# Router logits from the shared gate's third piece, another split of the experts' gate and up, and a new order of the token stage

## The edit

The router's 16 columns are laid beside the shared gate's third piece, which now makes 96 gate columns and the logits in one set of 128 columns; ScalarE copies the logits to spare rows and TensorE turns them by four transposes a block. The rows that go into the slots are normalised but no longer modulated; the modulation is done after the experts' rows are turned, by ScalarE on the way out of PSUM, in place of a VectorE copy. The shared term's base (rows times scale and gate) is made and added to x by GpSimd instead of VectorE; its shift enters the down projection as one more row. The first two pieces of the shared network and its down projection run one round later, and the tail's order is new. An expert's gate and up columns are laid out in one array of 704: two pieces in pairs as before, one piece that holds 64 up and 64 gate columns, and one of 64 columns (32 up, 32 gate) for which the two halves of the slots run in two column strips of TensorE.

```diff
+    PIECES_UP = [("whole", 0, 0), ("whole", 1, 0), ("mixed", 2, 0), ("split", 2, None), ("whole", 0, 1), ("whole", 1, 1), ("mixed", 2, 1)]
+    NU = len(PIECES_UP)
+    HALF_DONE = 4
...
         def up_expert(e, s, first, end):
...
             for n in range(first, end):
-                i, half = units[n]
-                at, width = FM[i]
+                kind, i, half = PIECES_UP[n]
+                bank = (s + n) % 2
                 if begun(e) or n >= 2:
-                    pe.wait_ge(hid_made, 2 * nm * e + n - 1)
-                for ps, w in ((ps_g, w_gate), (ps_u, w_up)):
+                    pe.wait_ge(hid_made, NU * e + n - 1)
+                if kind == "whole":
+                    for ps, at in ((ps_g, 2 * i * P), (ps_u, 2 * i * P + P)):
+                        for k in range(KC):
+                            last = pe.matmul(ps[:, bank, 0:HALF], w_up[:, s, k, at:at + P],
+                                             inT[:, s, k, half * HALF:half * HALF + HALF], start=k == 0, stop=k == KC - 1)
+                elif kind == "mixed":
                     for k in range(KC):
-                        last = pe.matmul(ps[0:width, n % 2, 0:HALF], w[:, s, k, at:at + width],
+                        last = pe.matmul(ps_g[:, bank, 0:HALF], w_up[:, s, k, 4 * P:5 * P],
                                          inT[:, s, k, half * HALF:half * HALF + HALF], start=k == 0, stop=k == KC - 1)
+                else:
+                    for k in range(KC):
+                        for slots in range(2):
+                            last = pe.matmul(ps_g[64 * slots:64 * slots + 64, bank, 0:HALF], w_up[:, s, k, 5 * P:5 * P + 64],
+                                             inT[:, s, k, slots * HALF:slots * HALF + HALF], start=k == 0, stop=k == KC - 1,
+                                             tile_position=(0, 64 * slots))
                 last.then_inc(gu_done, 1)
...
-        def make_logits(b):
-            pe.wait_ge(turn_taken[1], turns.through("final", b))
+        def turn_logits(b):
+            pe.wait_ge(logits_kept, b + 1)
             for c in range(2):
                 pe.wait_ge(out_taken[c], outs.before("logits", b))
                 for t in range(2):
-                    at = b * BT + (2 * c + t) * P
-                    for k in range(KC):
-                        last = pe.matmul(ps_out[:, c, t * E_:t * E_ + E_], m.h_even[:, k, at:at + P], m.router[:, k, 0:E_],
-                                         start=k == 0, stop=k == KC - 1)
+                    at = (2 * c + t) * P
+                    last = pe.transpose(ps_out[:, c, t * E_:t * E_ + E_], narrow[96:96 + E_, at:at + P], m.ident[96:96 + E_, 96:96 + E_],
+                                        tile_position=(96, 0))
                 last.then_inc(out_made[c], 1)
...
         def open_up(b, i):
...
+            if i == 2:
+                if b:
+                    act.wait_ge(out_made[1], outs.through("logits", b - 1))
+                act.activation(narrow[96:96 + E_], ps_turn[96:96 + E_, 0], ACT.Copy).then_inc(logits_kept, 1)
             act.activation(silu[0:width], ps_turn[0:width, 0], ACT.Sigmoid).then_inc(opened, 1)
...
+        def take_rows(e, s, i):
+            c0, c1 = PAIRS[i]
+            act.wait_ge(rows_turned, NP * e + i + 1)
+            for k in range(KC):
+                last = act.activation(inT[:, s, k, c0 * P:c1 * P].rearrange("p (c n) -> p c n", n=P),
+                                      ps_turn[:, (s + i) % 2, 0:(c1 - c0) * D].rearrange("p (c k n) -> p k c n", k=KC, n=P)[:, k],
+                                      ACT.Identity, bias=m.mod_cols[:, 1, 2, k:k + 1], scale=m.mod_cols[:, 1, 3, k:k + 1])
+            last.then_inc(rows_taken, 1)
...
         def step(e, s):
-            for n, (i, half) in enumerate(units):
-                width = FM[i][1]
-                act.wait_ge(gu_done, 2 * nm * e + n + 1)
-                act.activation(silu_e[0:width, n % 2], ps_g[0:width, n % 2, 0:HALF], ACT.Silu).then_inc(silued, 1)
+            for n, (kind, i, half) in enumerate(PIECES_UP):
+                bank = (s + n) % 2
+                if n == NU - 1 and not ended(e):
+                    take_rows(e + 1, 1 - s, 0)
+                act.wait_ge(gu_done, NU * e + n + 1)
+                if kind == "whole":
+                    act.activation(silu_e[:, bank], ps_g[:, bank, 0:HALF], ACT.Silu).then_inc(silued, 1)
+                elif kind == "mixed":
+                    act.activation(silu_e[0:64, bank], ps_g[64:128, bank, 0:HALF], ACT.Silu).then_inc(silued, 1)
+                else:
+                    act.activation(silu_e[0:32, bank], ps_g[32:64, bank, 0:HALF], ACT.Silu)
+                    act.activation(silu_e[64:96, bank], ps_g[96:128, bank, 0:HALF], ACT.Silu).then_inc(silued, 1)
...
         def add_shared(b):
...
-            dve.tensor_tensor(base, rows_of(b), m.gates[:, 1, 1:2].to_broadcast([P, TT, D]), ALU.mult).then_inc(based, 1)
...
-            dve.tensor_tensor(x_of(b), base, x_of(b), ALU.add).then_inc(x_out, 1)
...
         def rows_final(b):
             pool.wait_ge(ln_e.normed, b + 1)
-            pool.tensor_tensor(rows_of(b), xn_e, over_tiles(m.mod_rows[:, 3]), ALU.mult).then_inc(erow_scaled, 1)
-            pool.wait_ge(erow_scaled, b + 1)
-            pool.tensor_tensor(rows_of(b), rows_of(b), over_tiles(m.mod_rows[:, 2]), ALU.add).then_inc(erow, 1)
+            pool.tensor_tensor(base, rows_of(b), over_tiles(m.mod_rows[:, 3]), ALU.mult).then_inc(based, 1)
+            pool.wait_ge(based, b + 1)
+            pool.tensor_tensor(x_of(b), base, x_of(b), ALU.add).then_inc(erow, 1)
```

The end of TensorE's order, as far as the last blocks go:

```diff
         turn_final(7)
-        make_logits(7)
-        up(6, 2)
+        up(7, 2)
+        turn_logits(7)
+        up(6, 1)
         down(6)
-        count(7)
         up(7, 0)
         up(7, 1)
-        up(7, 2)
+        count(7)
         down(7)
```

More of the change, by code:

```diff
@@ L153, in place_weights @@
     m.spread = a.take(KC, P)
-    m.router = a.take(KC, 32)
-    m.s_gate, m.s_up = a.take(KC, FF), a.take(KC, FF)
+    m.s_gate, m.s_up = a.take(KC, FF + 32), a.take(KC, FF)
     m.s_down = a.take(len(FM), D)
@@ L1231, in tokens_programs @@
     HALF = CAP // 2
+    LAST_ROWS = FM[2][1] + 1
     FAR = float(4 * E_ * CAP)
@@ L1237, in tokens_programs @@
     nm = len(FM)
-    units = [(i, half) for half in range(2) for i in range(nm)]
+    PIECES_UP = [("whole", 0, 0), ("whole", 1, 0), ("mixed", 2, 0), ("split", 2, None), ("whole", 0, 1), ("whole", 1, 1), ("mixed", 2, 1)]
+    NU = len(PIECES_UP)
+    HALF_DONE = 4
     turns = Uses("attn0 attended0 attn1 attn2 mixed0 attended1",
-                 "up14 final5 up24 mixed7 up05 up15 final6 up25 up06 up16 final7 up26 up07 up17 up27",
-                 attn=0, up1=5, final=4, attended=1, up2=5, mixed=2, up0=4)
+                 "up13 final5 up25 mixed7 up04 up14 final6 up05 up26 up15 up06 final7 up27 up16 up07 up17",
+                 attn=0, up1=6, final=4, attended=1, up2=4, mixed=2, up0=5)
     outs = Uses("attend0 attend1 gate0 value0 attend2",
-                 "gate7 value7 count4 logits5 delta6 down4 count5 logits6 delta7 down5 count6 logits7 down6 count7 down7",
-                 gate=2, value=2, count=5, logits=4, delta=3, down=5, attend=0)
+                 "gate7 value7 count4 down3 delta6 logits5 down4 count5 logits6 delta7 down5 count6 logits7 down6 count7 down7",
+                 gate=2, value=2, count=5, down=6, delta=3, logits=4, attend=0)
+    ups = [call for call in turns.order if call[0].startswith("up")]
     banks = Uses("keys0",
@@ L1253, in tokens_programs @@
     attnT = a.take(KC, BT)
-    xn_c, xn_d, xn_e = a.take(TT, D), a.take(TT, D), a.take(TT, D)
+    xn_c, xn_d, base = a.take(TT, D), a.take(TT, D), a.take(TT, D)
     h_odd = a.take(KC, BT)
@@ L1262, in tokens_programs @@
     a = Carver(m.arena, m.odd_at)
-    w_gate, w_up = a.take(2, KC, FF), a.take(2, KC, FF)
+    w_up = a.take(2, KC, 2 * FF)
     rows_in = a.take(2, CT, HW)
@@ L1377, in load_up @@
         def load_up(e, s):
-            for dst, name in ((w_gate, "L1_ffn_w_gate"), (w_up, "L1_ffn_w_up")):
-                sp.dma_start(dst[:, s], expert(m.ins[name], e).rearrange("a (k p) n -> p (a k) n", p=P)).then_inc(w_in[s], 16)
+            sp.dma_start(w_up[:, s], expert(m.ins["gate_and_up"], e).rearrange("a (k p) n -> p (a k) n", p=P)).then_inc(w_in[s], 16)
         def load_down(e, s):
@@ L1386, in store_base @@
         def store_base(b):
-            sp.wait_ge(x_out, b + 1)
+            for c in range(2):
+                sp.wait_ge(out_taken[c], outs.through("down", b))
             sp.dma_start(out_dram[:, b * TT:b * TT + TT], x_of(b)).then_inc(out_done, 16)
@@ L1503, in turn_final @@
             pe.wait_ge(ln_e.normed, b + 1)
-            turn("final", b, xn_e)
+            turn("final", b, rows_of(b))
         def up(b, i):
-            at, width = FM[i]
-            for half, w in enumerate((m.s_gate, m.s_up)):
+            at = FM[i][0]
+            if i == 2:
```

(180 more changed lines are left out.)

45 lines of the change are left out of this document (20 added, 25 removed).

## The computation

```python
def _mlp(h, wg, wu, wd):
    return silu(h @ wg) * (h @ wu) @ wd
h = _layernorm(x) * (1 + cb) + sb
logits = h @ router_w + router_b                 # 256 x 16
vals, idx = top_k(softmax(logits), 2)            # and vals / sum(vals)
# each token goes to a slot (at most C = 640) of each of its two experts
expert_outputs = vmap(_mlp)(expert_inputs, w_gate, w_up, w_down)    # 256 -> 352 -> 256
x = x + gb * (h + _mlp(h, sw_gate, sw_up, sw_down) + gathered_and_weighted(expert_outputs))
```

## The kernel as it stood

| what | value |
|---|---|
| time, median of 3 runs | 2128.87 us (2128.86 to 2129.3) |
| profiled execution, span | 2126.4 us |
| TensorE (PE) busy | 1937.7 us, 91% |
| VectorE (DVE) busy | 1711.1 us, 80% |
| ScalarE (ACT) busy | 1423.3 us, 67% |
| GpSimd (POOL) busy | 942.3 us, 44% |
| silu of an expert's unit on ScalarE, mean | 437 ns |
| product of an expert's unit on VectorE, mean | 492 ns |

### One profiled run, no edit

One profiled execution on the slowest core, in us unless ns is written; L12 is line 12 of the kernel. 1 busy time (PEld: TensorE's weight loads), 2 busy tenths in 40 slices (PEclk: granted clock), 3 DMA queues, 4 the chain that ended last, 5 costly groups with the idle time before them and its releaser, 6 DMA issues. The chain is left out here.

```text
span 2126.4 us, 30282 instructions
## 1 busy us (share of the span) xinstructions
PE 1937.7 (91%) x10299; PEld 834.5 (39%) x10427; DVE 1711.1 (80%) x2497; ACT 1423.3 (67%) x1921; POOL 942.3 (44%) x825
## 2 busy tenths in 40 slices
PE   7889999989999989999899999889999988999997
PEld 4442222222222122222222222456666555777775
DVE  6779999999999999999999999757888874333332
ACT  5668999989999989999889999546445521111110
POOL 4764454443334343343433334244674662333434
PEclk9999999999999999999999999999999978999999
DMA  6652120222212031216230000110000114454541
GB/s 210 199 172 46 28 37 15 33 48 45 33 23 33 6 65 23 33 23 178 81 97 20 19 23 23 49 58 20 31 31 20 40 58 129 106 113 96 123 102 25
DMA packets 123390, 133.72 MB, mean 63 GB/s; under 512 B 33753, under 2 KB 117554, under 8 KB 122544
## 3 DMA queue, kind: packets, MB, share of 16 engines
q1 hardware_dynamic: 108656, 117.86, 20.6%
q0 software_dynamic: 14592, 14.08, 3.7%
HBM read 96.85 MB, written 50.63 MB: 69 GB/s over the span
## 5 line engine op out<-in xcount | busy, mean ns | idle before, releaser
L2441 DVE SCALAR_TENSOR_TENSOR arena<-ps,arena 128x1024 f32<-128x1024 f32 (+1 forms) x1071 | 1147.6, 1140 | 42.5 <-ACT arena L2402 34.4
L2402 ACT ACTIVATE arena<-ps 128x1024 f32<-128x1024 f32 (+1 forms) x1194 | 1041.7, 936 | 111.0 <-PE ps L2336 97.5
L2336 PE MATMUL ps<-arena 128*128 128x512 bf16 (+3 forms) x2176 | 581.1, 365 | 105.3 <-DVE arena L2441 78.5
L2352 PE MATMUL ps<-arena,values 128*32 128x512 f32 (+3 forms) x4608 | 565.7, 568 | 7.7 <-ACT arena L2389 4.3
L2458 POOL TENSOR_SCALAR arena<-arena 128x512 f32<-128x512 f32 x123 | 236.2, 1920 | 499.3 <-ACT arena L2407 499.2
L2336 PEld LDWEIGHTS ps<-arena 128*128 128x128 bf16 x2304 | 154.9, 97 | 696.3 <-DVE arena L2441 533.4
L1750 ACT ACTIVATE arena<-ps 128x320 f32<-128x320 f32 (+1 forms) x96 | 42.0, 437 | 292.9 <-PE ps L1571 292.9
L2167 POOL DMA_INDIRECT out<-values,slot_ids x80 | 124.1, 1551 | 224.1 <-DVE values L2037 197.2
L1571 PE MATMUL ps<-arena 128*128 128x320 f32 (+1 forms) x768 | 214.3, 435 | 0.6 <-DVE arena L1996 0.6
L2352 PEld LDWEIGHTS ps<-arena,values 128*32 128x32 f32 x4608 | 94.0, 108 | 231.2 <-issue 185.9
L2009 DVE TENSOR_TENSOR arena<-ps,arena 128x320 f32<-128x320 f32 (+1 forms) x96 | 47.2, 492 | 166.6 <-ACT arena L1750 166.6
(11 more groups left out here) (208 smaller groups left out, 1760.8 us busy)
## 6 DMA issues: line engine op xcount, KB each, us to landing
arena<-parts_dram SPq DMA_DIRECT2D x320, 64.0 KB, 2.2
parts_dram<-arena SPq DMA_DIRECT2D x32, 384.0 KB, 3.0
arena<-parts_dram SPq DMA_DIRECT2D x24, 512.0 KB, 7.2
slots_in_dram<-in_empty_slots SPq DMA_DIRECT2D x10, 1040.0 KB, 24.8
arena<-slots_in_dram SPq DMA_DIRECT2D x16, 650.0 KB, 4.9
arena<-in_L_ffn_w_gate SPq DMA_DIRECT2D x16, 352.0 KB, 3.1
arena<-in_L_ffn_w_up SPq DMA_DIRECT2D x16, 352.0 KB, 3.8
arena<-in_L_attn_x SPq DMA_DIRECT2D x8, 512.0 KB, 4.1
```

The costliest lines, as they stand in the source:

```text
L2336: last = pe.matmul(ps_s[:, unit.bank + i, p.at:p.at + p.width], m.k_stack[:, group.g % 2 * HG + p.head, p.kt * P:p.kt * P + P], q_stack[:, ...
L2352: last = pe.matmul(ps_o[32 * p.head:32 * p.head + 32, p.w0:p.w0 + p.width], m.values_flat[:, at:at + 32], probs[:, job.at % PROB_BANKS, p. ...
L2402: act.activation(probs[:, unit.slot:unit.slot + n], ps_s[:, unit.bank:unit.bank + n], ACT.Exp, scale=1.0 / DH ** 0.5).then_inc(exped, 1)
L2441: dve.scalar_tensor_tensor(p, ps_s[:, unit.bank:unit.bank + n], 0.0, p, ALU.not_equal, ALU.mult).then_inc(bank, 1)
```

## Forecast, written ahead of the run

TensorE was taken to bound the expert stage and nearly all the token stage, with the last block's routing chain setting the stretch between; gains of 14 (experts) + 8 (logits) + 3 (end) = 25 us gave 2104 us, range 2091 to 2116.

## Timing with the edit

Change in run time: +1.4%.

The change made the kernel slower: 2158.16 us median (2156.89 to 2159.89) against 2128.86 us before, a ratio of 1.0136 with a 95% interval of 1.0122 to 1.015. The forecast was 2104 us.

The account below looks back on a forecast made before the run.

Parts of the forecast that it names:

- I count 3 us of gain, from shared work left to fill the waits: End of token stage: shorter VectorE queue against last logits waiting for a gate and up piece; 3 us gain.
- the 18.02 us that VectorE is busy: Window between tokens and experts, TensorE busy 10.67 of 20 us: the last block's routing chain was said to set it.
- The one delay I did see: End of token stage: the last logits wait for a gate and up piece, about 3.6 us of TensorE.
- the logits save 1.3 us of TensorE work a block, 8 us in all: Token stage: four transposes replace sixteen logit records (1.88 us a block), on TensorE's path in about six of eight blocks.
- the experts gain 18 us from the paired records, less 4 us for the short pieces, 14 us: Expert stage: overlapping pairs save 4 records, 1.13 us an expert, 18 us for sixteen; 4 us off, 14 us gain.
- the wait for banks, for which I took off 4 us: Expert stage: short pieces leave ScalarE and VectorE less time to empty the two banks; 4 us taken off.

## Review

### Why the prediction was wrong

**The main cause.** The new order of the tail, not the new work, made the kernel slower. The tail from block 7's key mix to the first expert went from 139.1 us to 182.1 us. A run that kept the shared network a round later and changed only the order of the tail (with two more buffers, which that order needs) took 2121.23 us instead of 2158.16 us, and its tail 143.4 us.

**How the order costs it.** Every engine takes its list in order, and the last block's chain (norm, delta projection, final turn, logits, routing, scatter, rows) runs through all of them. After the change, shared work of older blocks stands ahead of links of that chain. The down projection of block 5 waits 8.4 us for a product whose sigmoid sits behind block 7's normalisation and block 6's exponentials on ScalarE. VectorE has to add that projection's result, and to make a product of block 6, before it comes to the sum that block 7's last normalisation needs: the sum starts 28.3 us after the start of block 7's delta projection, where it was 15.0 us. The final turn of block 7 then comes 36.8 us after that projection where it was 24.5 us. The count of block 6, ahead of the turn, waits 8.9 us for VectorE, but the kernel before also waited 6.3 us there, and the count ends (1771.2 us) when the normalisation does (1771.3 us). At the end the count of block 7 stands behind both remaining shared pieces, so TensorE runs out of work and waits 12.5 us for the rows. Of these links the runs show the order as a whole; the path through them is read from the trace.

**The clock adds to it.** In the tail the granted clock is 0.81 in place of 0.88 before; after the wait of 8.4 us the first four records of a down projection take 2.08 us at a granted clock of 0.50, and 1.03 us later in the same projection at 1.00: the lower and the upper of the two levels (1.2 and 2.4 GHz). The Trainium skill says on its page "TensorE: Matmul & The Clock Gate", Part 1, that the array falls to half its clock when idle. The trace agrees behind all three long waits: the granted clock is 0.50 there (1750.0 to 1752.6, 1771.3 to 1773.3 and 1823.6 to 1825.5 us). The better order has 0.93 in its tail and needs 11.9 us less busy time for the same matmuls.

**Step: "I count 3 us of gain, from shared work left to fill the waits".** This is the step that failed, by 46 us: the tail lost 43.0 us. I counted on shared work being left for the waits and never followed the engines' lists through the last two blocks, where the fillers had become things that the chain waits for. I also took the 18.02 us that VectorE is busy in the window from 1720 to 1740 us of the kernel before for the last block's routing. Only some 4.2 us of them are block 7's (the sum and the statistics of its last norm); the rest is shared work of blocks 5 and 6 and the routing of block 6, a queue in which the order decides. The one delay I did see, the last logits behind a gate and up piece, was priced at 3.6 us; with the old logit matmuls put back ahead of the third piece in all blocks the tail was 3.8 us shorter, but the time stayed at 2158.45 us.

**Step: the logits save 1.3 us of TensorE work a block, 8 us in all.** The work did go, the time did not. The rounds are 289.5 us long where they were 287.3 us (287.2 us in the run with only the tail's order changed, whose rounds are the same), with 11.6 us less TensorE work, part of it shared pieces that moved to the tail. With the old matmuls put back, TensorE has 6.7 us more to do in the rounds and they take only 1.0 us more, or 3.3 us against the 287.2 us. Most of the freed time turned into waits. In the rounds of after, from 1400 to 1645 us, TensorE's waits by what ended them:

```profile
PE ps L1515 <- ACT arena L1696: 4.2, 9, 0.5
PE ps L1529 <- DVE arena L2022: 3.5, 3, 2.4
PE ps L1540 <- DVE arena L1922: 2.8, 5, 0.6
```

The third piece now follows the modulation at once and waits about 0.5 us for it each time; the down projection waits for the bank that the search for places holds; the second pair of transposes waits for the bank of the delta projection, 0.56 us. The order before had the logit matmuls and other work in those places. In the kernel before, the counterparts in the same stretch were 0.5 us for up pieces, 0.5 us for the logits and none for the down projection.

**Step: the experts gain 18 us from the paired records, less 4 us for the short pieces, 14 us.** The direction was right; the stage gained 11.2 us. One expert took 20.51 us before and 19.83 us after, 0.68 us less, from start to start on TensorE. Expert 1, before:

```profile
1807.47 10.93 PE L1571 MATMUL ps<-arena 128*128 128x320 f32 x40
...
1827.98 2.32 PE L1571 MATMUL ps<-arena 128*128 128x320 f32 x8
```

After:

```profile
1849.36 4.47 PE L1576 MATMUL ps<-arena 128*128 128x320 f32 x16
1853.67 1.24 PE L1580 MATMUL ps<-arena 128*128 128x320 f32 x4
1854.88 1.30 PE L1585 MATMUL ps<-arena 128*64 128x320 f32 x8
1856.11 4.57 PE L1576 MATMUL ps<-arena 128*128 128x320 f32 x16
...
1869.19 3.12 PE L1576 MATMUL ps<-arena 128*128 128x320 f32 x11
```

From these starts, 16 whole records take 4.31 us, 0.269 us each, so four fewer would give 1.08 us; 0.40 us an expert is given back, 6.4 us for sixteen. It is not the wait for banks, for which I took off 4 us, since TensorE shows no idle time there. The pieces at the split are longer: the mixed one ahead of it 1.21 us from start to start (4 records, 1.08 us at 0.269), the split one 1.23 us, the whole ones behind it 4.41 us for 16 records: together 0.39 us more than 0.269 us for each pair and each whole record.

The Trainium skill says on its page "TensorEngine Tiling (Array Packing)", under Key Properties, that a change of the tiling mode drains TensorE; two changes an expert would be such a cost. The trace agrees in place (0.13, 0.15 and 0.10 us around the split piece), but no run here took the mode alone away.

**What is left.** Even with the better tail the gain was 0.28%, some 6 us by the ratio. By stages of its trace against before: experts 11.5 us less (330.4 against 341.9), tail 4.3 us more (143.4 against 139.1), rounds the same (287.2 against 287.3). So the 8 us of the logits did not come, and the tail still costs. Putting the shared network back in its old round, with the order of the kernel before in the tail, gave 2122.71 us, no difference that can be measured: the tail took 137.5 us and the rounds 296.4 us, so the later round mainly moves time from the rounds to the tail. Those rounds are 9.1 us longer than before (7.3 us by their end) at the same busy time of TensorE, and no run separates which part of the new token work costs that. The three waits were read from the trace and not undone one by one: how the 38.7 us that the other order took off the tail divide among them stays open.

### What to carry to other kernels

Before you move work into the last iterations of a pipeline as filler, write down the order of each engine for the last block and ask of every filler what stands behind it and what it waits for: filler that can wait belongs behind the chain on every engine, not only on the busiest. Work taken from a nearly full engine gains only if the neighbours in its order are ready; compare the stage's length, not its busy time. Buffer counts set the order too: a third and fourth buffer for one piece allowed the order that gave back 37 us.

### What the runs showed of the hardware

Two float32 matmuls in column strips of 64 do run side by side: 8 records took 1.23 us from start to start, and 8 whole ones at 0.269 us would take 2.15 us. These pairs and the pieces around them took 0.39 us an expert more than 0.269 us for each pair and each whole record, a third of what the pairing saves. After a wait of 8.4 us on TensorE its granted clock was 0.50 and four records took 2.08 us; once it was 1.00, four took 1.03 us.
